# The stretch before block 0: the order of the first block's chain and of the table and weight work

## The chip, the cores and the metric

The kernel runs on one core of a Trainium2 chip. The metric is the device time of one execution in microseconds (us), as the median of several runs. Five engines take part: TensorE (PE in the profile, its weight loads PEld), VectorE (DVE), ScalarE (ACT), GpSimd (POOL) and SyncE (SP, which here only issues transfers). Each works through its own instructions in order and waits for semaphores that the others raise.

## What is computed

8192 tokens (32 sequences of 256) of width 128 go through one layer:

```python
h = pe[x]                                   # a row of the position table for each id, 1250 ids
h = h + attention(layernorm(h), W, b)       # chunks of 2 tokens, decaying state, within a sequence
h = h + experts(layernorm(h), Wg, W1, b1, W2, b2)

# experts: the two largest of 8 gate probabilities, made to sum to 1; every expert sees every token
for i in range(2):
    w_in = x * top_p[..., i:i + 1]
    h = gelu(einsum('btd,edf->ebtf', w_in, W1) + b1)      # 8 experts, 512 wide
    out = out + einsum('ebtf,efd->btd', h, W2) + b2_sum
```

## The kernel before

The tokens are cut into 16 blocks of 512 (four tiles of 128 tokens, two sequences). Since h, and with it q, k and v, depend on the id alone, the kernel computes a table of h, q, k, v for all 1250 ids once (10 tiles of 125 ids, each row 2 KB) and stores it in HBM in five pairs of tiles; from block 1 on, a block's rows are fetched from that table by four gathers on GpSimd's queue. Block 0 doesn't wait for the table: its h rows are gathered from the position table, and its q, k and v are computed directly.

The main loop (`body`) goes over 32 chunks of the hidden width for each block. In chunk c TensorE computes z (three passes with the high and low halves of w1 and x, `hidden`), VectorE multiplies z by the two gates (`scale`, the tile zs), ScalarE takes the gelu (g), GpSimd adds the two (`add`, tile s), and TensorE accumulates the second product eight chunks later (`mix`). Every fourth chunk the second product is split too (s_hi on ScalarE, s_lo on VectorE). In fixed chunks of block b the front of block b+1 is put in between: q and k turned, scores, attention factors (att), the residual h_mid, the norm, the turning of x (xT, x_hi, x_lo), logits, gates. In block 0, TensorE turns block 1's q after chunk 2, when the gathered rows of block 1 must be there.

Before block 0 all of this is done once for block 0 itself, and beside it stands the work on table and weights, with no planner: the order is the order written out on each engine.

- TensorE: fillers on the identity matrix (`keep_warm`), the transposes of the normalised table (`tab_turn`), block 0's q, k, v and scores, the table products into three PSUM banks in turn (`tab_rows`: a product waits until the bank of three tiles earlier has been emptied), attend, the turning of x, the logits. Before block 0 it waits for all eight experts' w1_lo.
- ScalarE: q, the table's turned tiles, the rounding of w1 to its high part (`w1_high`, w_hi in the rows), the emptying of the first four table tiles (`tab_rows`, L492), the normalising of block 0 (`normalise`, L425), x_hi and xT (`x_high`).
- VectorE: statistics, k, v, the attention factors, the low part of w1 by subtraction (`w1_low`, L551, w_lo in the rows), the residual (L586), the emptying of table tiles 4 to 9 with the bias (`tab_late`, L674), x_lo (L551), the two largest logits (`top_two`), the gates.
- GpSimd: reciprocal roots (`rstd_of`) and shifts (`shift_of`), the bias on table tiles 0 to 3 in two additions (`add_bias`, L361), the exponential of the second gate (`exps`), then the ids of block 1, a wait for all stores of the table, and the four gathers.
- SP: the loads; then the five pairs of table stores in order, each after its pair is complete.

Of the kernel before, what the change touches and what calls it, by code (L numbers as in the profile page):

```python
# [105 lines left out]
def build(nc, tok, pe, w_qkv, b_qkv, w_gate, w1, b1, w2, b2, between_d, within_d, ident_d, out, table_d, gate_d):  # L106
# [9 lines left out]
    with ctx:  # L116
# [5 lines left out]
        def sem(name):  # L122
            return ctx.enter_context(nc.semaphore(name))
# [87 lines left out]
            sem(n) for n in ("tab_psum", "tab_raw", "tab_ok", "tab_late_ok", "tab_stored"))  # L211
        w1_hi_ok, w1_lo_ok = sem("w1_hi_ok"), sem("w1_lo_ok")
        warmed = sem("warmed")
        cols_psum, cols_ok, b2_ok, b2_twice_ok, pool_consts = (
            sem(n) for n in ("cols_psum", "cols_ok", "b2_ok", "b2_twice_ok", "pool_consts"))

# [100 lines left out]
        def _(pool):  # L317
# [21 lines left out]
            def shift_of(a):  # L339
                pool.tensor_tensor(minus_mean[:], mean_var[:, :, 0], minus_one[:], ALU.mult).then_inc(minus_mean_ok, 1)  # L340
                pool.wait_ge(minus_mean_ok, a + 1)
                pool.wait_ge(rstd_ok, a + 1)
                pool.tensor_tensor(minus_shift[:], minus_mean[:], rstd[:], ALU.mult).then_inc(shift_ok, 1)  # L343

            def exps(a):
                pool.wait_ge(top_ok, a * TILES + TILES)
                pool.tensor_tensor(top_rel[:], top[:, :, 1], top[:, :, 0], ALU.subtract).then_inc(top_rel_ok, 1)
                pool.wait_ge(top_rel_ok, a + 1)
                pool.tensor_tensor(top_exp[:, 1], euler[:], top_rel[:], ALU.pow).then_inc(top_exp_ok, 1)

# [7 lines left out]
            def add_bias(j):  # L358
                pair = tab[:, j:j + TAB_STORE, D:]
                pool.wait_ge(tab_raw, j + TAB_STORE)  # L360
                pool.tensor_tensor(pair, pair, b_all[0:tab_p, :].rearrange("p (o d) -> p o d", o=1).broadcast_to(  # L361
                    [tab_p, TAB_STORE, 3 * D]), ALU.add).then_inc(tab_ok, 1)
# [16 lines left out]
            rstd_of(row_moments_ok, row_var_eps_ok, row_rstd_ok, 0)  # L379
            pool.wait_ge(const_in, 48)  # L380
            add_bias(0)
            add_bias(2)
            rstd_of(moments_ok, var_eps_ok, rstd_ok, 0)
            shift_of(0)
            exps(0)
            pool.wait_ge(ids_in, 16)
            take_ids(1)
# [24 lines left out]
        def _(act):  # L412
            b1_col = cols[:, ROW_B1:ROW_B2]

            def round_off(dst, src, done):
                act.activation(dst, src, ACT.Copy).then_inc(done, 1)  # L416
# [4 lines left out]

            def normalise(a, par):
                act.wait_ge(shift_ok, a + 1)
                for t in range(TILES):
                    act.activation(xn[:, t, :], h_mid[:, par, t, :], ACT.Identity, bias=minus_shift[:, t:t + 1],  # L425
                                   scale=rstd[:, t:t + 1]).then_inc(normed, 1)

            def x_high(a, par):
                act.wait_ge(xT_psum, a + 1)
                round_off(x_hi[:, par, :], even[:], x_hi_ok)  # L430
                act.activation(xT[:], even[:], ACT.Copy).then_inc(xT_ok, 1)

            def y_bias(b, par):
                act.wait_ge(mixed, b * CHUNKS + CHUNKS)
# [48 lines left out]
            def w1_high(experts):  # L483
                act.wait_ge(w1_in, 16)
                for e in experts:
                    part = slice(e * CHUNKS // EXPERTS, (e + 1) * CHUNKS // EXPERTS)
                    round_off(w1_hi[:, part], w1_raw[:, part], w1_hi_ok)

            def tab_rows(tiles):
                for j in tiles:  # L490
                    act.wait_ge(tab_psum, j + 1)
                    act.activation(tab[:, j, D:], tab_bank(j)[0:tab_p, 0:3 * D], ACT.Copy).then_inc(tab_raw, 1)  # L492

            w1_high(range(0, 4))
            tab_rows(range(0, 4))
            w1_high(range(4, EXPERTS))
            tab_rows(range(4, TAB_EARLY))
            normalise(0, 0)
            x_high(0, 0)
            act.wait_ge(b2_twice_ok, 1)  # L500
# [32 lines left out]
        def _(dve):  # L533
# [15 lines left out]
            def low(dst, full, hi, hi_ok, count, done):  # L549
                dve.wait_ge(hi_ok, count)  # L550
                dve.tensor_tensor(dst, full, hi.bitcast(F32), ALU.subtract).then_inc(done, 1)  # L551
# [40 lines left out]
            def top_two(a):  # L592
                for t in range(TILES):
                    dve.max(top[:, t, :], odd[:, t * EXPERTS:(t + 1) * EXPERTS]).then_inc(top_ok, 1)
# [71 lines left out]
            def w1_low(experts):  # L666
                for e in experts:
                    part = slice(e * CHUNKS // EXPERTS, (e + 1) * CHUNKS // EXPERTS)
                    low(w1_lo[:, part], w1_raw[:, part], w1_hi[:, part], w1_hi_ok, e + 1, w1_lo_ok)

            def tab_late(tiles):
                for j in tiles:
                    dve.wait_ge(tab_psum, j + 1)
                    dve.tensor_tensor(tab[:, j, D:], tab_bank(j)[0:tab_p, 0:3 * D], b_all[0:tab_p, :], ALU.add  # L674
                                      ).then_inc(tab_late_ok, 1)
# [8 lines left out]
            att_seq(0, 0)  # L684
            att_seq(0, 1)
            att_norm(0)
            w1_low(range(0, 4))
            residual(0, 0)
            statistics(0, 0)
            await_statistics(0)  # L690
            moments(moments_ok)
            tab_late(range(TAB_EARLY, TAB_EARLY + 2))
            tab_late(range(TAB_EARLY + 2, tab_tiles))
            w1_low(range(4, 6))
            low(x_lo[:, 0], even[:], x_hi[:, 0], xT_ok, 1, x_lo_ok)
            w1_low(range(6, EXPERTS))
            await_logits(0)
            top_two(0)
            low(w2_lo[:], w2_sb[:, SPLIT_CHUNKS.start:SPLIT_CHUNKS.stop:SPLIT_CHUNKS.step, :], w2_hi[:], w2_hi_ok, 1, w2_lo_ok)
            gates(0)  # L700

# [40 lines left out]
        def _(te):  # L742
# [49 lines left out]
            def x_turn(a):  # L792
                if not first(a, 2):
                    te.wait_ge(o_ok, a - 1)
                te.wait_ge(normed, a * TILES + TILES)
                turn(even, lambda t: xn[:, t, :], xT_psum)

            def logit(a):
# [23 lines left out]
            def hidden(b, par, c):  # L822
                if not (first(b) and c < ZBUFS):
                    te.wait_ge(zs_ok, b * CHUNKS + (c - ZBUFS + 1))
                passes(z[c % ZBUFS][:], w1_hi[:, c, :], w1_lo[:, c, :], x_hi[:, par], x_lo[:, par]).then_inc(z_ok, 1)
# [17 lines left out]
            def keep_warm(n):  # L843

                for _ in range(n):
                    te.matmul(acc[1][:, 0:P], ident[:], ident[:], start=True, stop=True)
# [28 lines left out]
            te.wait_ge(row_normed, TILES)  # L875
            te.wait_ge(cols_ok, 1)
            turn(even, lambda t: xn[:, t, :], row_xT_psum)
            keep_warm(8)

            te.wait_ge(wa_in, 32)  # L880
            te.wait_ge(row_xT_ok, 1)
# [5 lines left out]
            mm.then_inc(v_psum, 1)  # L887
            score(0, 0)
            score(0, 1)
            tab_turn(1)  # L890
            tab_turn(2)
            te.wait_ge(v_ok, 1)
            tab_rows(range(0, 4))
            attend(0, 0)
            tab_rows(range(4, tab_tiles))
            x_turn(0)
            logit(0)
            te.wait_ge(w1_lo_ok, EXPERTS)

            def body(b, par, rows_left=True, front_left=True):  # L900
                a, nxt = b + 1, 1 - par
                for c in range(CHUNKS):
                    if c == 0:
                        te.wait_ge(x_lo_ok, b + 1)
                    hidden(b, par, c)
                    if c >= LAG:
                        if c == LAG and first(b):
                            te.wait_ge(w2_lo_ok, 1)
                        mix(b, par, c - LAG)
                    elif not first(b):  # L910
                        mix(b - 1, nxt, CHUNKS + c - LAG)
                    if first(b) and c == 1:
                        spread_first_gates()
                    if c == PE_AT["yT"] and not first(b):
                        if front_left:
                            y_turn(b - 1, att_ok, a * TILES + 2)
                        else:
                            y_turn(b - 1, x_lo_ok, b + 1)
                    if front_left and c == PE_AT["q"] + first(b):
                        q_turn(a, nxt)  # L920
                    if front_left and c == PE_AT["k"] + first(b):
                        k_turn(a, nxt)
                    if front_left and c == PE_AT["scores0"]:
                        score(a, 0)
                    if front_left and c == PE_AT["scores1"]:
                        score(a, 1)
                    if front_left and c == PE_AT["attended"]:
                        attend(a, nxt)
                    if front_left and c == PE_AT["xT"]:
                        x_turn(a)  # L930
                    if front_left and c == PE_AT["logits"]:
                        logit(a)
                    if front_left and c == PE_AT["gate_rows"]:
                        gate_turn(a)
# [27 lines left out]
```

## Time and profile before

| | us |
|---|---|
| median of 3 runs | 933.89 |
| lowest, highest | 933.45, 934.09 |
| the profiled execution | 934.59 |
| its span, first to last instruction | 932.8 |

The profile is that one execution. Its times count from the start of the span; 1.8 us of the profiled execution lie outside it. Busy time of an engine leaves out the issuing of transfers and the waiting for semaphores; an instruction that has begun and stands waiting for access to memory counts as busy.

### The profile page before, as it was taken

The numbers are of one execution on the slowest core, as the hardware profiler recorded it, in microseconds if no ns is written. First come the engines' busy times: TensorE is split into PE (matmuls) and PEld (weight loads), VectorE is DVE, ScalarE is ACT, GpSimd is POOL, SyncE is SP. The second block draws the span as 40 slices with busy tenths as digits, with TensorE's granted clock in tenths as the row PEclk, the third lists the DMA queues.
The fourth block names the chain that finished last, engine by engine and source line by source line (L and its number), as shares of the span: only waits on it lengthen the run. The fifth ranks groups of instructions, "written<-read, shape, count | busy, mean of one in ns | idle before, by whom it ended". The sixth has DMA issues, their size and how long they took to land.

```text
span 932.8 us, 13847 instructions
## 1 busy us (share of the span) xinstructions
PE 896.6 (96%) x3502; PEld 603.7 (65%) x3502; DVE 889.1 (95%) x1261; ACT 710.0 (76%) x820; POOL 795.4 (85%) x703
## 2 busy tenths in 40 slices
PE   6678999999999999999999999999999999999998
PEld 5455666666666676666667666666766666666664
DVE  5789999999999999999999999999999999999995
ACT  2457878778786877878687887869788786888885
POOL 3467989989898998989899898989989899888985
PEclk9898999999999999999999999999999999999999
DMA  7720010201101010110101011010101102000000
GB/s 230 149 63 12 25 54 24 58 1 46 34 25 56 23 55 2 46 34 23 56 23 38 20 34 45 24 56 23 34 23 35 45 23 56 22 2 12 24 12 11
DMA packets 29141, 36.80 MB, mean 39 GB/s; under 512 B 10349, under 2 KB 20593, under 8 KB 29090
## 3 DMA queue, kind: packets, MB, share of 16 engines
q1 hardware_dynamic: 24162, 20.30, 7.6%
q0 software_dynamic: 4928, 15.99, 6.1%
q14 instruction: 40, 0.33, 0.1%
q8 instruction: 11, 0.18, 0.1%
HBM read 29.47 MB, written 6.82 MB: 39 GB/s over the span
## 4 chain that ended last, share of the span: by engine, by line
PE 59%; DVE 26%; issue 11%; POOL 1%; DMA 1%; DVEq 1%; ACT 0%; POOLq 0%; ACTq 0%
PE acc L840 23%; DVE zs L635 15%; PE z L745 9%; PE z L747 8%; PE z L746 8%; DVE s_lo L551 3%; PE acc L747 2%; PE acc L746 2%; PE acc L745 2%; PE even L752 1%; PE odd L803 1%; DVE att L562 1%; DVE stats L536 1%; DVE w_lo L551 1%; DVE att L579 1%
## 5 line engine op out<-in xcount | busy, mean ns | idle before, releaser
L355 POOL TENSOR_TENSOR tab_room<-g 128x512 f32<-128x512 f32 x512 | 673.8, 1336 | 66.7 <-ACT g L450 59.5
L450 ACT ACTIVATE g<-zs,cols 128x1024 f32<-128x1024 f32 x512 | 576.8, 1146 | 178.3 <-DVE zs L635 168.4
L635 DVE TENSOR_TENSOR zs<-z,w_raw 128x1024 f32<-128x1024 f32 x512 | 602.1, 1212 | 13.4 <-PE z L747 8.5
L840 PE MATMUL acc<-tab_room,w_sb 128*128 128x512 f32 x768 | 392.8, 594 | 0.0
L745 PE MATMUL z<-x_hi,w_hi 128*128 128x512 f32 x512 | 313.5, 612 | 10.3 <-DVE zs L635 9.3
L747 PE MATMUL z<-x_hi,w_lo 128*128 128x512 f32 x512 | 203.4, 397 | 0.0
L746 PE MATMUL z<-x_lo,w_hi 128*128 128x512 f32 x512 | 203.1, 397 | 0.0
L551 DVE TENSOR_TENSOR s_lo<-tab_room,s_hi 128x512 fp32r<-128x512 f32 x128 | 175.3, 1369 | 0.7 <-ACT s_hi L416 0.4
L840 PEld LDWEIGHTS acc<-tab_room,w_sb 128*128 128x128 f32 x768 | 145.3, 189 | 35.8 <-issue 1.7
L745 PEld LDWEIGHTS z<-x_hi,w_hi 128*128 128x128 f32 x512 | 97.7, 191 | 90.2 <-issue 55.2
L746 PEld LDWEIGHTS z<-x_lo,w_hi 128*128 128x128 f32 x512 | 98.0, 191 | 62.2 <-issue 55.8
L747 PEld LDWEIGHTS z<-x_hi,w_lo 128*128 128x128 f32 x512 | 96.9, 189 | 23.0
L416 ACT ACTIVATE s_hi<-tab_room 128x512 fp32r<-128x512 f32 x128 | 78.8, 616 | 2.0 <-PE acc L747 1.9
L329 POOL DMA_INDIRECT rows<-row_q_k_v_by_id,ids_now x60 | 62.7, 1044 | 10.0 <-issue 6.5
L745 PE MATMUL acc<-s_hi,w_hi 128*128 128x512 f32 x128 | 51.2, 400 | 2.5 <-DVE s_lo L551 2.5
L747 PE MATMUL acc<-s_hi,w_lo 128*128 128x512 f32 x128 | 51.2, 400 | 0.0
L746 PE MATMUL acc<-s_lo,w_hi 128*128 128x512 f32 x128 | 50.9, 398 | 0.0
L425 ACT ACTIVATE xn<-h_mid,minus_shift,rstd 128x128 f32<-128x128 f32 x64 | 26.2, 479 | 5.5 <-POOL minus_shift L343 5.5
L745 PEld LDWEIGHTS acc<-s_hi,w_hi 128*128 128x128 f32 x128 | 24.0, 188 | 9.5 <-DVE s_lo L551 2.3
L746 PEld LDWEIGHTS acc<-s_lo,w_hi 128*128 128x128 f32 x128 | 24.1, 188 | 6.1 <-issue 0.5
L747 PEld LDWEIGHTS acc<-s_hi,w_lo 128*128 128x128 f32 x128 | 24.0, 188 | 5.4
L335 POOL TENSOR_TENSOR var_eps<-mean_var,eps 128x4 f32<-128x4 f32 x17 | 3.4, 202 | 25.3 <-DVE mean_var L547 25.3
(112 smaller groups left out, 553.8 us busy)
## 6 DMA issues: line engine op xcount, KB each, us to landing
w_raw<-gate_by_token SPq DMA_DIRECT2D x15, 512.0 KB, 3.7
out_h<-w_raw SPq DMA_DIRECT2D x16, 256.0 KB, 2.6
row_q_k_v_by_id<-tab_room SPq DMA_DIRECT2D x5, 448.0 KB
w_raw<-in_L_ffn_W SPq DMA_DIRECT2D x1, 2048.0 KB, 8.4
rows<-row_q_k_v_by_id,ids_now POOLq DMA_INDIRECT x60, 3.4
tab_room<-in_L_tok_pe SPq DMA_DIRECT2D x2, 280.0 KB
row_q_k_v_by_id<-tab_room SPq DMA_DIRECT2D x5, 52.0 KB
gate_by_token<-gate_rows SPq DMA_DIRECT2D x15, 4.0 KB
```

The source lines that it names most:

```text
L329: pool.indirect_dma_start(out=dst, out_offset=None, in_=table, in_offset=bass.IndirectOffsetOnAxis(ap=ids_now[:, t:t + 1], axis=0)).then_i ...
L355: pool.tensor_tensor(s[:, c % SBUFS, :], g[:, c % ZBUFS, 0, :], g[:, c % ZBUFS, 1, :], ALU.add).then_inc(s_ok, 1)
L416: act.activation(dst, src, ACT.Copy).then_inc(done, 1)
L425: act.activation(xn[:, t, :], h_mid[:, par, t, :], ACT.Identity, bias=minus_shift[:, t:t + 1], scale=rstd[:, t:t + 1]).then_inc(normed, 1)
L450: act.activation(g[:, c % ZBUFS], zs[:, c % ZBUFS], ACT.Gelu, bias=b1_col[:, c:c + 1]).then_inc(g_ok, 1)
L536: dve.bn_stats(stats[:, t, :], src[:, t, :]).then_inc(done, 1)
L551: dve.tensor_tensor(dst, full, hi.bitcast(F32), ALU.subtract).then_inc(done, 1)
L635: dve.tensor_tensor(zs[:, c % ZBUFS], both, gate_all[:, par], ALU.mult).then_inc(zs_ok, 1)
L745: te.matmul(psum, w_hi, m_hi, start=start, stop=False)
L746: te.matmul(psum, w_hi, m_lo, start=False, stop=False)
L747: return te.matmul(psum, w_lo, m_hi, start=False, stop=stop)
L840: mm = te.matmul(acc[par][:], w2_sb[:, c, :], s[:, c % SBUFS, :], **ends)
```

## The change

The order before block 0 is changed on four engines, and some work moves between them.

- TensorE: the table transposes 1 and 2 stand where eight fillers stood, ahead of q. Three table products instead of four go ahead of attend. The wait for all of w1_lo before block 0 becomes one wait for each expert, ahead of its first chunk in block 0.
- ScalarE: table tiles 0 and 1 are emptied first, then one expert's w1 is rounded, then tiles 2 and 3, then the other seven experts. It normalises two of block 0's four tiles. xT is copied ahead of x_hi.
- VectorE: one expert's w1_lo instead of four ahead of the residual; it normalises the other two tiles of block 0, between table tiles 5 and 6; w1_lo of experts 1 and 2 ahead of x_lo, of expert 3 behind it, of experts 4 to 7 behind the two largest logits; it takes the difference of these (`top_rel`) in block 0.
- GpSimd: the second addition of the bias goes behind root and shift.

```diff
             def exps(a):
-                pool.wait_ge(top_ok, a * TILES + TILES)
-                pool.tensor_tensor(top_rel[:], top[:, :, 1], top[:, :, 0], ALU.subtract).then_inc(top_rel_ok, 1)
+                if not first(a):
+                    pool.wait_ge(top_ok, a * TILES + TILES)
+                    pool.tensor_tensor(top_rel[:], top[:, :, 1], top[:, :, 0], ALU.subtract).then_inc(top_rel_ok, 1)
                 pool.wait_ge(top_rel_ok, a + 1)
...
             add_bias(0)
-            add_bias(2)
             rstd_of(moments_ok, var_eps_ok, rstd_ok, 0)
             shift_of(0)
+            add_bias(2)
             exps(0)
...
             def normalise(a, par):
                 act.wait_ge(shift_ok, a + 1)
-                for t in range(TILES):
+                for t in range(TILES // 2 if first(a) else TILES):
...
             def x_high(a, par):
                 act.wait_ge(xT_psum, a + 1)
-                round_off(x_hi[:, par, :], even[:], x_hi_ok)
-                act.activation(xT[:], even[:], ACT.Copy).then_inc(xT_ok, 1)
+                if first(a):
+                    act.activation(xT[:], even[:], ACT.Copy).then_inc(xT_ok, 1)
+                    round_off(x_hi[:, par, :], even[:], x_hi_ok)
+                else:
+                    round_off(x_hi[:, par, :], even[:], x_hi_ok)
+                    act.activation(xT[:], even[:], ACT.Copy).then_inc(xT_ok, 1)
...
-            w1_high(range(0, 4))
-            tab_rows(range(0, 4))
-            w1_high(range(4, EXPERTS))
-            tab_rows(range(4, TAB_EARLY))
+            tab_rows(range(0, 2))
+            w1_high(range(0, 1))
+            tab_rows(range(2, TAB_EARLY))
+            w1_high(range(1, EXPERTS))
             normalise(0, 0)
             x_high(0, 0)
...
             att_norm(0)
-            w1_low(range(0, 4))
+            w1_low(range(0, 1))
             residual(0, 0)
             statistics(0, 0)
             await_statistics(0)
             moments(moments_ok)
             tab_late(range(TAB_EARLY, TAB_EARLY + 2))
+            dve.wait_ge(rstd_ok, 1)
+            for t in range(TILES // 2, TILES):
+                dve.tensor_scalar(xn[:, t, :], h_mid[:, 0, t, :], mean_var[:, t, 0:1], rstd[:, t:t + 1],
+                                  ALU.subtract, ALU.mult).then_inc(row_half_normed, 1)
             tab_late(range(TAB_EARLY + 2, tab_tiles))
-            w1_low(range(4, 6))
-            low(x_lo[:, 0], even[:], x_hi[:, 0], xT_ok, 1, x_lo_ok)
-            w1_low(range(6, EXPERTS))
+            w1_low(range(1, 3))
+            low(x_lo[:, 0], even[:], x_hi[:, 0], x_hi_ok, 1, x_lo_ok)
+            w1_low(range(3, 4))
             await_logits(0)
             top_two(0)
+            dve.wait_ge(top_ok, TILES)
+            dve.tensor_tensor(top_rel[:], top[:, :, 1], top[:, :, 0], ALU.subtract).then_inc(top_rel_ok, 1)
+            w1_low(range(4, EXPERTS))
             low(w2_lo[:], w2_sb[:, SPLIT_CHUNKS.start:SPLIT_CHUNKS.stop:SPLIT_CHUNKS.step, :], w2_hi[:], w2_hi_ok, 1, w2_lo_ok)
             gates(0)
...
-                te.wait_ge(normed, a * TILES + TILES)
+                te.wait_ge(normed, a * TILES + TILES // 2)
                 turn(even, lambda t: xn[:, t, :], xT_psum)
...
             turn(even, lambda t: xn[:, t, :], row_xT_psum)
-            keep_warm(8)
+            tab_turn(1)
+            tab_turn(2)
...
             score(0, 0)
             score(0, 1)
-            tab_turn(1)
-            tab_turn(2)
             te.wait_ge(v_ok, 1)
-            tab_rows(range(0, 4))
+            tab_rows(range(0, TAB_BANKS))
             attend(0, 0)
-            tab_rows(range(4, tab_tiles))
+            tab_rows(range(TAB_BANKS, tab_tiles))
+            te.wait_ge(row_half_normed, TILES // 2)
             x_turn(0)
             logit(0)
-            te.wait_ge(w1_lo_ok, EXPERTS)
...
                     if c == 0:
                         te.wait_ge(x_lo_ok, b + 1)
+                    if first(b) and c % (CHUNKS // EXPERTS) == 0:
+                        te.wait_ge(w1_lo_ok, c * EXPERTS // CHUNKS + 1)
                     hidden(b, par, c)
```

## Rows read from the trace of the kernel before

**Rows 1.** The page: busy us (share of the span) and instructions.

```profile
PE 896.6 (96%) x3502; PEld 603.7 (65%) x3502; DVE 889.1 (95%) x1261; ACT 710.0 (76%) x820; POOL 795.4 (85%) x703
```

**Rows 2.** Timeline of VectorE, later blocks: start, us, line, operation, out<-in, idle before.

```profile
198.17 0.69 DVE L551 TENSOR_TENSOR x_lo<-even,x_hi 128x512 fp32r<-128x512 f32 x1 [0.19 <-ACT xT L431]
...
253.06 0.69 DVE L551 TENSOR_TENSOR x_lo<-even,x_hi 128x512 fp32r<-128x512 f32 x1 [0.19 <-ACT xT L431]
```

**Rows 3.** Timeline of VectorE, 14 to 55 us.

```profile
14.22 1.37 DVE L646 TENSOR_SCALAR tab_xn<-tab_room,tab_mean_var,tab_rstd 125x128 f32<-125x128 f32 x5
...
31.62 0.38 DVE L547 BATCH_NORM_AGGREGATE mean_var<-stats 128x2 f32<-128x6 f32 x4
...
36.31 0.56 DVE L674 TENSOR_TENSOR tab_room<-z,b_all 125x384 f32<-125x384 f32 x1 [0.72 <-PE z L872]
...
42.97 0.16 DVE L609 TENSOR_TENSOR gate<-top_exp,odd 128x8 f32<-128x8 f32 x1
45.96 3.49 DVE L635 TENSOR_TENSOR zs<-z,w_raw 128x1024 f32<-128x1024 f32 x3 [2.83 <-ACT w_raw L420]
53.13 1.23 DVE L635 TENSOR_TENSOR zs<-z,w_raw 128x1024 f32<-128x1024 f32 x1 [3.68 <-PE z L747]
```

**Rows 4.** The chain of waits in order of time, 0 to 95 us: start, us, what.

```profile
15.01 1.79 PE acc L846 x16
...
24.44 5.64 DVE w_lo L551 x4
...
46.82 3.83 DMA rows<-row_q_k_v_by_id,ids_now
...
55.71 3.49 DVE s_lo L551
...
73.15 3.60 DVE s_lo L551
```

**Rows 5.** Timeline of GpSimd, 25 to 44 us.

```profile
25.30 4.24 POOL L361 TENSOR_TENSOR tab_room<-tab_room,b_all 125x768 f32<-125x768 f32 x2 [12.15 <-ACT tab_room L492]
...
32.37 1.02 POOL L337 TENSOR_TENSOR rstd<-var_eps,minus_half 128x4 f32<-128x4 f32 x1
...
42.94 1.06 POOL L329 DMA_INDIRECT rows<-row_q_k_v_by_id,ids_now  x1 [0.29 <-POOL ids_now L321]
```

**Rows 6.** Timeline of TensorE, 24 to 40 us.

```profile
24.92 0.88 PE L872 MATMUL z<-wa,tab_xnT 128*125 128x384 f32 x2 [1.34 <-ACT tab_room L492]
...
26.97 1.45 PE L872 MATMUL acc<-wa,tab_xnT 128*125 128x384 f32 x4
...
36.07 0.82 PE L752 MATMUL even<-ident,xn 128*128 128x128 f32 x4
38.07 1.06 PE L803 MATMUL odd<-wa,xT 128*128 128x8 f32 x8 [1.18 <-ACT xT L431]
```

**Rows 7.** Timeline of ScalarE, 22 to 38 us.

```profile
22.21 2.18 ACT L416 ACTIVATE w_hi<-w_raw 128x512 fp32r<-128x512 f32 x4
...
33.87 1.65 ACT L425 ACTIVATE xn<-h_mid,minus_shift,rstd 128x128 f32<-128x128 f32 x4 [5.47 <-POOL minus_shift L343]
36.93 0.60 ACT L416 ACTIVATE x_hi<-even 128x512 fp32r<-128x512 f32 x1 [1.42 <-PE even L752]
```

**Rows 8.** Windows: length, busy by engine (instructions), TensorE's granted clock, DMA share, GB/s.

```profile
12.00:16.00 4.00, 2.83 (x22) 2.30 (x22) 3.65 (x16) 1.39 (x3) 1.07 (x2) 1.00 0.96 310
...
30.00:39.00 9.00, 5.23 (x18) 3.24 (x18) 7.11 (x20) 3.68 (x7) 1.59 (x4) 0.81 0.85 264
...
36.00:37.00 1.00, 0.89 (x5) 0.58 (x3) 0.69 (x2) 0.07 (x1) 0.00 (x0) 0.74 0.94 344
...
50.60:53.30 2.70, 2.60 (x9) 2.21 (x10) 0.17 (x1) 1.45 (x2) 0.48 (x2) 0.50 0.00 0
```

**Rows 9.** Transfers by line: size of each, median us from issue to landing.

```profile
out_h<-w_raw SPq DMA_DIRECT2D x16, 256.0 KB, 2.6
```

**Rows 10.** VectorE's line 551 by form: ns least/median/most, first and last start.

```profile
L551 DVE TENSOR_TENSOR s_lo<-tab_room,s_hi x128: 681/1295/3599, 55.7 to 922.1; 128x512 fp32r<-128x512 f32 x128
```

More of the change, by code:

```diff
@@ L213, in build @@
         warmed = sem("warmed")
+        row_half_normed = sem("row_half_normed")
         cols_psum, cols_ok, b2_ok, b2_twice_ok, pool_consts = (
```

## The prediction

> **What bounds the kernel now.** I read the page's busy shares first, then the chain of waits, then each engine's timeline up to 56 us, and last the windows with clock and bytes. VectorE is busy 95% of the span [rows 1]. From block 2 on everything repeats with one period: the same subtraction for x_lo stands at 198.17 and at 253.06 us, 54.89 us apart [rows 2], with VectorE full. The change touches nothing in that loop, so it can only move the moment at which the loop gets going; what it saves there should reach the end whole. So I look for what lets block 0 run. VectorE's fourth scaling of block 0 (chunk 3) starts at 53.13, after 3.68 us of idling for TensorE [rows 3]; TensorE had been standing at the turning of block 1's q until the gathered rows of block 1 landed, 46.82 + 3.83 = 50.65 us [rows 4]. The four gathers start at 42.94 on GpSimd [rows 5], behind GpSimd's exponential for the gates and behind a wait for the whole q, k, v table to be stored. Two chains therefore meet at 53.13. The gate chain makes the first three scalings possible at 45.96 (3.49 us, done at 49.45 [rows 3]). The gather chain lets the fourth go. Today the gather chain is later by 3.68 us, and its start is set by the gate chain through GpSimd's order.
>
> **The change part by part, as clock times of the profiled run.**
>
> *Before q.* The eight fillers on TensorE run 15.01 to 16.80 [rows 4]; q follows. They give way to six table transposes, which were behind the scores; four transposes take at most 0.86 us in a row shown (36.07 to 36.93 [rows 6, 7]). The last two need VectorE's last normalised table tile, 14.22 + 1.37 = 15.59 [rows 3], so q starts near 15.95: 0.85 us sooner. Bounds: nothing, and 1.2 us (if it starts with that tile). ScalarE's copies of those transposes come after qT in its order as before, so they hold nothing up.
>
> *Attention.* The attention factors are ready at 24.44 [rows 4], now 23.6. TensorE's attend stood behind the fourth table product, which waited 1.34 us (until 24.92) for ScalarE to empty a bank, because ScalarE did four w1 roundings first, 2.18 us from 22.21 [rows 6, 7]. Now only three products go ahead of it and need no emptied bank. Attend itself runs from the end of that product to 26.97 [rows 6], about 1.35 us and its tail, so it ends at 25.1. The residual then stood at 30.08 behind four w1 subtractions, 5.64 us [rows 4]; one of them is left ahead of it and ends before 25.1 (0.68 us at least, [rows 10] for the same form). So the residual moves by 5.0 us. Statistics and moments follow unchanged: mean and variance, at 31.62 + 0.38 = 32.00 [rows 3], come at 27.0, the reciprocal root, 32.37 + 1.02 [rows 5], at 28.4, the shift, two short steps on (33.83 today, where ScalarE begins [rows 7]), at 28.85.
>
> *Normalising.* VectorE now takes two of four tiles when the root is there: two at about 0.28 us (five such cost 1.37 [rows 3]), done at 29.0. ScalarE takes the other two at 0.41 us each (four cost 1.65 [rows 7]). But ScalarE is late: its fourth table copy needs a product that now follows attend (25.85), ends at 26.3, and then seven w1 roundings of 0.545 us [rows 7] stand in front: 30.1, and 30.95 with the two tiles. TensorE's last table product needs VectorE's copy of tile 6, which now stands behind the normalising: 29.0 + 0.56 [rows 3], then 0.7 us, 30.25, so ScalarE is the last. The turning of x moves from 36.07 [rows 6] to 30.95, 5.1 us; 1.2 us more was to be had had ScalarE been free.
>
> *Logits and gates.* Turning 0.86 us, xT copied first (0.6 us, as x_hi's copy [rows 7], which is no longer ahead of it), logits 1.06 us [rows 6]: 33.4. VectorE meanwhile does x_lo (needs x_hi, 32.95) and one subtraction, 34.25, then the maxima (0.35) and the difference, 0.2 us on VectorE instead of GpSimd: 34.85. Now comes the price of the order: before the gates VectorE has four subtractions (2.6 us) and the one for w2 (1.21, estimated as twice 0.6). GpSimd's exponential, 1.0 us, runs beside them. In the trace, four such subtractions beside two GpSimd additions took 5.64 us instead of 2.6 [rows 4, 5], each engine standing while the other had its turn. So I let the exponential cost VectorE its 1.0 us: gates at 34.85 + 2.6 + 1.0 + 1.2 + 0.6 = 40.25, against 42.97 + 0.16 = 43.13 [rows 3]. That is 2.9 us sooner; 3.9 if they do not collide. The way from gates to the first scaling is 2.83 us today (43.13 to 45.96): scalings from 43.1, three of them to 46.6.
>
> *Gathers.* GpSimd leaves the exponential near 36.5 instead of 42.5, so the wait for the stored table now decides, and it is late. The stores go out in pairs of tiles and in order; the second pair waits for GpSimd's second addition of the bias, which is moved behind the shift: 28.85 + 1.65 (two took 4.24 with one subtraction of 0.7 and 0.25 us of standing in it [rows 5]) = 30.5. VectorE's last tile is done at 31.0, so from 30.5 the remaining four pairs (each 125 x 2 rows of 2 KB; together 2.05 MB) go back to back. In the stretch where they go today the DMA moves 264 GB/s with gaps, 344 in its best microsecond [rows 8]; I take 300: 6.8 us (6.0 to 7.8). For start and completion I take what a store of 256 KB leaves of its 2.6 us [rows 9] after 0.85 us of data: 1.8. Together 39.1 (38.3 to 40.1), gathers at 39.2 instead of 42.94: 3.7 us sooner (2.8 to 4.6). The page DMA: Bandwidth & Descriptors of the Trainium skill (Anatomy of one DMA) reckons a transfer at a fixed 2.0 us and its bytes at 436 GB/s; by that estimate these pairs take 2.0 + 4.7 = 6.7 us instead of my 8.6, and the gathers go 5.6 us sooner. The trace does not agree so far: its best microsecond of this store is 344 GB/s.
>
> *Sum.* From the first gather to the fourth scaling 53.13 - 42.94 = 10.2 us are unchanged, so it starts at 49.4, and the third scaling is done at 46.6, 2.8 us before it is needed: the gate chain is covered by the gather chain, and would cost only beyond that. Removing 3.7 us: span 932.8 to 929.1; the profiled execution took 934.59, so 930.9. The median of the runs shown, 933.89, is 0.7 below it: **930.2 us**. The w1 subtractions taken apart by expert cost nothing: TensorE's chunks 0 to 3 need the first, 4 to 7 the second, all long done. The other moved table copies lie in VectorE's idle time.
>
> **The rivals.** 0.2% (1.9 us) is about what a measurement can tell from no change.
>
> *Block 0 runs better too.* In block 0 two subtractions for s_lo take 3.49 and 3.60 us [rows 4] where the least of 128 is 0.68 and the median 1.30 [rows 10]: they stand up to 2.9 us behind GpSimd's additions. Where the two engines' turns fall depends on their relative start, and the gates now come 0.8 us later relative to the gathers than today. If one such wait falls away: 930.2 - 2.8 = 927.4. Against it: the first three scalings still end well before the gathered rows are there, and what follows those rows keeps its order.
>
> *The stores drain faster than they do today.* At 344 GB/s and half of the 1.8 us they end at 30.5 + 6.0 + 0.9 = 37.4; the gathers go 5.4 us sooner, the fourth scaling at 47.7, still behind the third: 928.5. For it: they now go back to back with no gap between pairs. Against it: only one microsecond of nine came to that rate. The page's 436 GB/s, above, would give 928.3.
>
> *Most of it is given back.* Either one more wait of 2.8 us in block 0, which gives 933.0, or TensorE's clock. Where TensorE had stood before the turning of block 1's q it was granted 0.50, its 1.2 GHz level, while the stretch before q has 1.00, 2.4 GHz [rows 8]. If without the eight fillers the clock fell there, the 3.6 us of q, k, v and scores would double and the first 0.85 us be lost; the whole chain down to the stores hangs on it, so 930.2 + 4.4 = 934.6, no change. The skill's page TensorE: Matmul & The Clock Gate (Part 1: The HAM clock gate) has the clock follow how busy the array has lately been, which speaks against taking fillers out. The trace bears it out for the long stall alone: before q TensorE kept 1.00, and the transposes that come in for the fillers leave no gap behind them.
>
> *Slower: the store queue becomes the bound.* SP waits for the second pair in order, with three pairs behind it. If the second bias addition ended not at 30.5 but after 34.2, the gathers would start later than 42.94, each microsecond costing one; if GpSimd stood behind VectorE's copies, normalising and subtractions until 36 it would be 1.7 us slower, 935.6. For it: the two engines do hold each other up [rows 4, 5]. Against: between 28.85 and 31.0 VectorE does no such subtraction, and GpSimd's root ran its 1.02 us beside VectorE's table copies today.
>
> *Nothing reaches the end* because the transfer was hidden anyway: against it stands the chain, which runs through the gathers.
>
> **How the numbers follow.** The forecast, 929.2 to 931.2 by its own bounds: 0.57. Better block 0: 0.15. Faster stores: 0.06. Given back or no effect, 932.1 to 935: 0.16. Slower: 0.06. The first three are faster by over 0.2%: 0.78; the fourth is within 0.2%: 0.16; the last slower: 0.06. The range takes in the better cases and reaches to the given-back one at its single wait: 926.8 to 933.1.
>
> **What would show it.** In the changed profile: q at about 16.0; attend straight after the attention factors, ending near 25; ScalarE's two tiles of xn ending near 31 behind its w1 roundings, and no wait of ScalarE for the shift; gates near 40; SP's second pair at 30.5 and the stores ending near 39; GpSimd's gathers released by the store, near 39; chunk 3's scaling near 49.4, and VectorE idle again just before it. Later x_lo subtractions should stand 3.7 us earlier in each block. It is wrong if the gathers start later than 41, if the scaling of chunk 3 is released by something other than the gathered rows, or if the distance from it to block 3's x_lo changes by over a microsecond.

## The result and the profile after

| | before | after |
|---|---|---|
| median of 7 runs, us | 933.89 | 937.84 |
| lowest to highest | 932.28 to 935.0 | 937.03 to 940.6 |
| the profiled execution, and its span | 934.59, 932.8 | 937.71, 935.9 |

The ratio is 1.0046 [1.0031, 1.0061]: slower, where the prediction had 930.2 us and faster. The page of after, answering [rows 1], shows no engine with noticeably more work (VectorE 1.6 us less, GpSimd 0.4 us more); VectorE has three instructions more (two normalised tiles and the difference of the logits):

```profile
span 935.9 us, 13823 instructions
...
PE 893.8 (95%) x3486; PEld 601.0 (64%) x3486; DVE 887.5 (95%) x1264; ACT 709.1 (76%) x818; POOL 795.8 (85%) x702
```

Two questions follow: did the chain before block 0 gain what was predicted, and where did the time go? First the chain, engine by engine. VectorE's timeline of after, 28 to 55 us (columns as in [rows 2], against [rows 3, 4]):

```profile
28.82 0.60 DVE L701 TENSOR_SCALAR xn<-h_mid,mean_var,rstd 128x128 f32<-128x128 f32 x2 [0.51 <-POOL rstd L338]
...
34.56 2.49 DVE L557 TENSOR_TENSOR w_lo<-w_raw,w_hi 128x512 fp32r<-128x512 f32 x4
...
38.52 0.16 DVE L615 TENSOR_TENSOR gate<-top_exp,odd 128x8 f32<-128x8 f32 x1
43.02 3.48 DVE L641 TENSOR_TENSOR zs<-z,w_raw 128x1024 f32<-128x1024 f32 x3 [4.34 <-ACT w_raw L422]
51.40 1.23 DVE L641 TENSOR_TENSOR zs<-z,w_raw 128x1024 f32<-128x1024 f32 x1 [4.90 <-PE z L760]
...
54.32 1.91 DVE L557 TENSOR_TENSOR s_lo<-tab_room,s_hi 128x512 fp32r<-128x512 f32 x1
```

TensorE's timeline of after, 15 to 50 us (against [rows 6]):

```profile
15.83 1.09 PE L896 MATMUL odd<-xT,wa 128*128 128x512 f32 x2
...
24.97 0.39 PE L802 MATMUL odd<-rows,att 128*128 128x128 f32 x2
...
31.07 0.63 PE L765 MATMUL even<-ident,xn 128*128 128x128 f32 x4 [0.16 <-ACT xn L427]
...
38.73 3.62 PE L831 MATMUL acc<-ident,gate 128*128 128x128 f32 x16 [3.48 <-DVE gate L615]
...
48.97 1.12 PE L765 MATMUL even<-ident,rows 128*128 128x128 f32 x4 [5.86 <-DMA rows<-row_q_k_v_by_id,ids_now]
```

GpSimd's timeline of after, 25 to 43 us (against [rows 5]), and behind it the chain of waits of after between SP's second pair and the gathers:

```profile
27.76 1.02 POOL L338 TENSOR_TENSOR rstd<-var_eps,minus_half 128x4 f32<-128x4 f32 x1
...
29.18 1.92 POOL L363 TENSOR_TENSOR tab_room<-tab_room,b_all 125x768 f32<-125x768 f32 x1
34.72 1.40 POOL L351 TENSOR_TENSOR top_exp<-euler,top_rel 128x4 f32<-128x4 f32 x1 [3.62 <-DVE top_rel L710]
...
41.22 1.06 POOL L330 DMA_INDIRECT rows<-row_q_k_v_by_id,ids_now  x1 [4.72 <-DMA row_q_k_v_by_id<-tab_room]
```

```profile
31.12 0.31 SPq L304
...
36.60 3.85 DMA row_q_k_v_by_id<-tab_room
```

The early chain did what was worked out for it. The turning of x moved from 36.07 to 31.07, the gates from 42.97 to 38.52, and the gathers are now released by the stored table. But the gathers gained only 1.72 us (42.94 to 41.22), and the fourth scaling the same, 1.73 (53.13 to 51.40). Block 0 itself then ran better: its s_lo took 1.91 us instead of the 3.49 of [rows 4]. So later blocks did begin earlier. VectorE's timeline of after, against [rows 2]:

```profile
249.15 0.69 DVE L557 TENSOR_TENSOR x_lo<-even,x_hi 128x512 fp32r<-128x512 f32 x1 [0.19 <-ACT xT L437]
...
305.55 0.69 DVE L557 TENSOR_TENSOR x_lo<-even,x_hi 128x512 fp32r<-128x512 f32 x1 [0.19 <-ACT xT L437]
```

The first row stands 3.91 us ahead of 253.06 in before. The second is 56.40 us behind the first, where [rows 2] have 54.89. From here on the loop itself is slower, which the prediction had excluded. The same ten blocks as windows, columns as in [rows 8], before and then after:

```profile
253.06:802.37 549.31, 542.30 (x2132) 365.45 (x2131) 543.01 (x750) 435.99 (x501) 492.49 (x431) 1.00 0.11 34
```

```profile
249.15:805.53 556.38, 543.34 (x2132) 364.99 (x2131) 545.32 (x750) 435.97 (x501) 493.60 (x431) 1.00 0.11 33
```

With the same instructions, and TensorE's clock granted in full (2.4 GHz) in both, these ten blocks take 7.07 us longer. That closes the account: -3.91 up to block 4's x_lo, +7.07 over ten blocks, -0.06 behind them, +3.1 in all, the difference of the spans. The loss comes once in two blocks (periods 56.40, 54.91, 56.37, 54.89, 56.38, 54.87, 56.36 ...), and two blocks are one turn of the loop that VectorE runs. What stands in the slow blocks? VectorE's timeline where the loop jumps back, in before and then in after, and VectorE's waits of after from 260 to 760 us (sum, times, longest):

```profile
268.11 4.61 DVE L635 TENSOR_TENSOR zs<-z,w_raw 128x1024 f32<-128x1024 f32 x4
272.63 1.03 DVE L551 TENSOR_TENSOR s_lo<-tab_room,s_hi 128x512 fp32r<-128x512 f32 x1
```

```profile
264.20 4.60 DVE L641 TENSOR_TENSOR zs<-z,w_raw 128x1024 f32<-128x1024 f32 x4
269.57 1.64 DVE L557 TENSOR_TENSOR s_lo<-tab_room,s_hi 128x512 fp32r<-128x512 f32 x1 [0.76 <-issue]
...
381.27 1.24 DVE L557 TENSOR_TENSOR s_lo<-tab_room,s_hi 128x512 fp32r<-128x512 f32 x1 [1.10 <-issue]
```

```profile
DVE s_lo L557 <- issue: 4.7, 5, 1.1
```

In before, s_lo follows the scaling without a gap. In after there is a gap of 0.76 to 1.10 us, five times, once a turn, put down to "issue": the engine waited for nothing that the profile shows. They sum to 4.7 us. The s_lo behind each then takes 7.18 us over the five, not 5 x 1.03 = 5.15, another 2.0, presumably because it starts late and so stands longer behind GpSimd's additions. Together 6.7 of the 7.07.

An engine that waits for no semaphore may be waiting for its instructions. The page of either kernel lists 40 packets, 0.33 MB, on an instruction queue (q14). The packet records in the trace give their times; these are the starts of the 8 KB pieces within one turn, us:

```
before              379.34  381.73  384.12  426.51  474.03
after               376.87  379.54  381.94  425.29  472.98
```

So instructions are fetched again on every turn, the first three pieces 2.4 to 2.7 us apart just as VectorE's loop jumps back (that they are VectorE's, the experiments show). In before that is no less so, and costs nothing visible.

The trace also records VectorE's branch and register instructions, which the timelines leave out. In after the branch that closes a turn stands at 375.61 and the next instruction of the loop at 378.64, 3.03 us later. Five instructions of the loop then begin, the last at 378.96, but the sixth, s_lo, only at 381.27. In before the way from the branch to the loop is as long (378.03 to 381.11), but two scalings from ahead of the branch keep VectorE busy meanwhile, and s_lo follows the first scaling of the loop without a gap.

### The profile page after: what moved, and what is told of

Same layout as the page of the kernel before. It is cut to its first block, busy times and chain, and to the rows that moved or that the text cites. A ratio compares the mean times of both kernels' runs of the same rounds, so it can differ in the third digit from the quotient of the medians.

```text
span 935.9 us, 13823 instructions
## 1 busy us (share of the span) xinstructions
PE 893.8 (95%) x3486; PEld 601.0 (64%) x3486; DVE 887.5 (95%) x1264; ACT 709.1 (76%) x818; POOL 795.8 (85%) x702
## 4 chain that ended last, share of the span: by engine, by line
PE 60%; DVE 24%; issue 12%; DMA 1%; POOL 1%; DVEq 1%; SPq 1%; ACT 0%; ACTq 0%; POOLq 0%
PE acc L853 23%; DVE zs L641 15%; PE z L758 9%; PE z L760 8%; PE z L759 8%; DVE s_lo L557 3%; PE acc L760 2%; PE acc L759 2%; PE acc L758 2%; PE even L765 1%; PE odd L816 1%; DVE att L568 1%; DVE stats L542 1%; DVE att L585 1%; DVE h_mid L592 1%
```

## The experiments

Theory A (position): only the place of the loop in VectorE's program counts. The three added instructions moved the loop's head against the edge of a piece, so that s_lo, a few instructions into the loop, now lies behind the edge and waits for the next piece. Theory B (phase): starting earlier shifted VectorE against GpSimd or the fetches. For A, instructions without work are put at the head of VectorE's program; each writes a scratch column that nothing reads. Theory S, on the start: the table's stores, not the gate chain, now bound it.

**Three idle instructions in the kernel before.** Nothing else of the change is in it.

```diff
+        pad = sb("pad", [P, 16])
...
+            for n in range(3):
+                dve.memset(pad[:, n:n + 1], 0.0)
             for n, half in enumerate(TAB_HALVES):
```

> The kernel before, with nothing changed but three stores of zero to a scratch tile, put at the head of VectorE's program where VectorE waits 4.8 us for its first table tile. They shift all of VectorE's later instructions by three places, which is the number that the change adds on VectorE ahead of the loop. Theory A (position): the loss of the changed kernel, 1.49 us in each of five loop turns, comes from where the loop's head lies in VectorE's program, so it comes here too: 933.9 + 7.5 = 941.4 us, with VectorE idle 0.8 to 1.1 us for no recorded reason behind the first scaling of blocks 4, 6, 8, 10 and 12. Theory B (phase): the loss comes from the changed relative start of the engines in block 0, so nothing is lost here: 933.9 us.

Measured: 936.87 us (933.53 to 938.97) against 932.46 for before beside it, 1.0045 [1.0031, 1.0058], about the ratio of the change. VectorE's timeline has the same gap at the same place; behind it the window of the same ten blocks:

```profile
271.85 1.73 DVE L552 TENSOR_TENSOR s_lo<-tab_room,s_hi 128x512 fp32r<-128x512 f32 x1 [0.66 <-issue]
...
383.01 0.69 DVE L552 TENSOR_TENSOR s_lo<-tab_room,s_hi 128x512 fp32r<-128x512 f32 x1 [0.57 <-issue]
```

```profile
251.56:804.40 552.84, 541.43 (x2132) 364.22 (x2131) 543.47 (x750) 435.84 (x501) 493.90 (x431) 1.00 0.11 34
```

Five gaps sum to 3.1 us. A turn loses 1.4 where s_lo then takes 1.73, and about 0.3 where it takes 0.69. The ten blocks take 3.53 us more than in before, half of the 7.07 of the change. So the size is well below what A expected, and that the two ratios agree is in part chance: the change's is its loss less its gain ahead of the loop. B, by which nothing should change, falls.

**Six idle instructions in the kernel before**, `range(6)` in the same edit.

> The kernel before with six stores of zero at the head of VectorE's program: the loop's head moves three places further than with three. Position theory, with its mechanism (the piece that holds the loop's head ends a few instructions behind it, and the next piece comes 2.4 us later): now even the first scaling of the loop lies behind that edge, so its 1.1 us no longer cover the second piece. The stall moves from behind the first scaling to ahead of it and grows from 0.6 to about 1.7 us in each of five turns: 8.5 us more than the kernel before, and up to 12 where additions of GpSimd are met as well. If three places more change nothing (the same stall as with three, some 4 us in all), the edge isn't where I take it to be.

Measured: 941.41 (938.42 to 943.76) against 933.43, 1.0073 [1.0047, 1.0099]. The edge moved ahead of the first scaling of the loop, and the gap is larger:

```profile
380.80 3.47 DVE L636 TENSOR_TENSOR zs<-z,w_raw 128x1024 f32<-128x1024 f32 x3
386.02 1.23 DVE L636 TENSOR_TENSOR zs<-z,w_raw 128x1024 f32<-128x1024 f32 x1 [1.75 <-ACT g L451]
```

The profile names ScalarE's g, but the one needed here was done at 381.46; a wait for instructions appears here under the last semaphore it finds. Of the loop's instructions, the first two begin at 383.61 and 383.72, the third only at 385.94. So two run ahead of the gap where with three idle instructions five did (380.66 to 381.23): three more put ahead, three fewer before the edge. Five such gaps make 9.3 us, and the ten blocks take 7.8 more than in before:

```profile
254.42:811.51 557.09, 541.77 (x2132) 364.04 (x2131) 541.50 (x750) 436.38 (x501) 491.56 (x431) 1.00 0.11 33
```

**Twelve idle instructions in the kernel before**, `range(12)`.

> The kernel before with twelve stores of zero: its loop's head then lies exactly where the one of the changed kernel with nine lies. Theory A: no stall, 933.9 us, or up to 1 us less if the kernel before loses a little at the loop's turn that doesn't show as idle time. Theory B: 933.9 us. It is the partner of the changed kernel with nine, so that the prologue alone can be read from the two: A expects them 3.5 to 3.9 us apart, B expects the changed one 4 us slower.

Measured: 933.07 (931.34 to 935.86) against 932.46, 1.0000 [0.9987, 1.0014]. Of the page's DMA queues (packets, MB, share), before and then this kernel:

```profile
q14 instruction: 40, 0.33, 0.1%
```

```profile
q14 instruction: 15, 0.12, 0.0%
```

25 packets, five turns of five pieces, are gone: nothing is fetched on this queue between 267.07 and 847.02 us. Only VectorE's program was changed, so these were VectorE's instructions. From the branch to the next instruction of the loop it is 0.31 us (377.94 to 378.25). Yet it is no faster than before (the ten blocks take 549.23 us, there 549.31), so where the gap is hidden the fetch costs nothing.

**Nine idle instructions in the changed kernel**, `range(9)`: the whole change, with the loop in the place of the kernel above.

> The changed kernel with nine such stores of zero at the head of VectorE's program. Theory A: the loop's head is moved off the bad place (its fetched piece then holds some hundred instructions instead of about five), the five stalls go, and the 7.5 us with them: 937.8 - 7.5 = 930.3 us. Theory B: 937.8 us, as the order of the work and its start are the same.

Measured: 930.86 (929.51 to 933.06) against 932.46, 0.998 [0.9967, 0.9994]. No refetch, no gap, periods 54.85 to 54.96:

```profile
54.37 1.58 DVE L558 TENSOR_TENSOR s_lo<-tab_room,s_hi 128x512 fp32r<-128x512 f32 x1
...
373.49 4.60 DVE L642 TENSOR_TENSOR zs<-z,w_raw 128x1024 f32<-128x1024 f32 x4
378.02 1.03 DVE L558 TENSOR_TENSOR s_lo<-tab_room,s_hi 128x512 fp32r<-128x512 f32 x1
```

The same reordering starts as early as after and does not lose it again: B falls here too. The same kernel a second time:

> The changed kernel with nine stores of zero once more, as the partner of the next two on the same chip: 2 to 3 us below the kernel before.

930.6 (928.94 to 932.77) against 933.27, 0.9973 [0.9962, 0.9984]. The profiled execution has span 929.6, 2.0 more than the first one's 927.6, and they part in block 0:

```profile
53.37 3.48 DVE L558 TENSOR_TENSOR s_lo<-tab_room,s_hi 128x512 fp32r<-128x512 f32 x1
```

Its gathers were even 0.35 us earlier (40.73). Where the turns of VectorE and GpSimd fall in block 0 is thus worth about 2 us, and differs between executions of one kernel.

**The change without its two moves onto VectorE.** ScalarE normalises all four tiles and GpSimd takes the difference; VectorE's program has its old length ahead of the loop; TensorE's waits are put back to match.

```diff
-                for t in range(TILES // 2 if first(a) else TILES):
+                for t in range(TILES):
...
-            dve.wait_ge(rstd_ok, 1)
-            for t in range(TILES // 2, TILES):
-                dve.tensor_scalar(xn[:, t, :], h_mid[:, 0, t, :], mean_var[:, t, 0:1], rstd[:, t:t + 1],
-                                  ALU.subtract, ALU.mult).then_inc(row_half_normed, 1)
...
-            dve.tensor_tensor(top_rel[:], top[:, :, 1], top[:, :, 0], ALU.subtract).then_inc(top_rel_ok, 1)
```

> The changed kernel without the two moves of work to VectorE: ScalarE normalises all four tiles of block 0 and GpSimd takes the difference of the two largest logits, as in the kernel before; all the rest of the new order stays. VectorE's program has its old length ahead of the loop. Theory A: no stall in the loop; the turning of x comes 0.9 us later than in the changed kernel and the gates about 1.5 us later, both of which the stored table hides (gathers at 41.2 us as in the changed kernel): 930.5 us. Theory B: the prologue is as early as in the changed kernel, so the same loss as there: 937 to 938 us.

Measured: 931.11 (929.48 to 933.43) against 932.46, 0.9974 [0.9962, 0.9987]. It refetches in every turn (q14: 40 packets) and has no gap. The two moves that were to help the chain are those that made the loop slow, and are not needed for the gain.

**The second bias addition last**, in the changed kernel with nine idle instructions, to see whether the stores bound the start.

```diff
             shift_of(0)
-            add_bias(2)
             exps(0)
+            add_bias(2)
```

> The changed kernel with nine stores of zero, and the second addition of the bias put behind the exponential: the doubled cost. Nothing of the chain to the gates waits for it; only the stores of the second pair and of the three behind it do. Theory S: the second pair goes out near 38.2 instead of 31.0 us, the gathers start 7.2 us later, near 48.3, and all of it reaches the end: 938 us. Rival (the gates' chain is the bound and the gathers have room): the delay is partly hidden, under 934 us.

Measured: 937.2 (936.53 to 939.43) against 933.43, 1.0048 [1.0025, 1.0071]. GpSimd's timeline:

```profile
37.26 2.02 POOL L364 TENSOR_TENSOR tab_room<-tab_room,b_all 125x768 f32<-125x768 f32 x1
...
49.12 1.06 POOL L331 DMA_INDIRECT rows<-row_q_k_v_by_id,ids_now  x1 [9.24 <-DMA row_q_k_v_by_id<-tab_room]
```

The addition 8.3 us later than in the kernel with the idle instructions alone (29.00), the gathers 8.0 later (41.08), the time 6.3 later: theory S holds, though 1.7 us of the delay did not reach the end.

**The second bias addition first**, back in its old place ahead of root and shift, run twice.

```diff
             add_bias(0)
+            add_bias(2)
             rstd_of(moments_ok, var_eps_ok, rstd_ok, 0)
             shift_of(0)
-            add_bias(2)
```

> The changed kernel with nine stores of zero, and the second addition of the bias put back ahead of root and shift, as in the kernel before. Theory S (the stored table is the bound of the start): the second pair's store goes out at 28.4 instead of 31.0 us, the transfers then run through from about 29.3, 2.56 MB, and end near 38, the gathers start at 40.1 instead of 41.1 though root and gates come 1.0 us later: 929.9 us against 930.9, and this would be the best version. Rival (the gates' chain is the bound): root, gates and all that follows come 1.0 us later, 931.9 us.

> The same with the second addition of the bias ahead of root and shift. Theory S (the stored table bounds the start): 1.0 to 1.6 us below its partner, since the gathers started 1.6 us earlier in the profile shown although that execution's q came 0.9 us later. Rival (the two are alike, the lower median was chance of the chip): within 0.5 us of its partner.

Measured: 930.63 (928.39 to 931.02), 0.9962 [0.9949, 0.9976], and the second time 929.95 (929.11 to 931.24), 0.9969 [0.9957, 0.998], beside 930.6 for the kernel with idle instructions alone. The gathers come at 39.44 and 40.32, against 41.08 and 40.73. That they help the time is not settled; the intervals overlap. TensorE's q in the first of them, and in the kernel with idle instructions alone:

```profile
15.90 1.94 PE L900 MATMUL odd<-xT,wa 128*128 128x512 f32 x2
```

```profile
15.66 1.09 PE L900 MATMUL odd<-xT,wa 128*128 128x512 f32 x2
```

The passes took nearly twice as long; over 16 to 20 us the granted clock was 0.69 there and 1.00 here. Everything up to the attention factors came about 1.5 us later for it, which may hide part of what the earlier addition gives.

**Both without idle instructions**: no moves onto VectorE, and the bias addition in its old place.

> No scratch stores: the new order without the two moves of work to VectorE, so that the loop's head lies where it did, and with the second addition of the bias ahead of root and shift. Position theory: no stall in the loop. Theory S: gathers near 39 us. Together about as fast as the one ahead of it, 3 to 4 us below the kernel before; if the moves to VectorE are worth their microsecond in the chain to the gates, up to 1 us slower than that.

Measured: 930.22 (929.02 to 930.52) against 933.27, 0.9966 [0.9951, 0.998]: faster than before and after, neither of which has idle instructions either. It owes the change the moved weight work and table copies alone.

## Why the prediction was wrong

*The step that failed:* "The change touches nothing in that loop, so it can only move the moment at which the loop gets going; what it saves there should reach the end whole." No line of the loop was touched, but three instructions were added ahead of it on the same engine. That moved its head against an edge of the fetched pieces, and the loop lost 7.07 us over ten blocks. Three idle instructions alone gave the same gap and half of that loss, nine more in the changed kernel took it away, and leaving out the added three did too. What stays inferred is where exactly the edge lies: that it moves from behind s_lo (before), to ahead of s_lo (three more), to ahead of the first scaling (six more) is read from the order of the recorded instructions and from the gaps, not from addresses. The page Runtime: NRT & Kernel Launch of the Trainium skill (Instruction fetch mechanics) has a taken branch whose target is outside the two pages held stop execution until that page is fetched, and gives 256 instructions to a block of 16 KiB. The trace agrees on the branch: the next instruction came 3.03 us behind it with the fetch and 0.31 without. By the page's size, as an estimate, an 8 KB piece holds 128 instructions, and VectorE's loop, 313 as compiled, fits three pieces if it starts early in one and else needs four. The trace has five pieces a turn, one more than that; why stays open. The trace adds that VectorE itself stood only where the edge came a few instructions behind the loop's head.

*The gather chain* was right in its order and off by half in size: 1.72 us sooner, not 3.7. SP's second pair went out at 31.12, not 30.5, as the bias addition took 1.92 instead of 1.65 and began 0.33 later (+0.6). The stores landed at 36.60 + 3.85 = 40.45, 9.33 us behind that, not 8.6 (+0.7), and the first gather began 0.77 behind the landing, where 0.1 was allowed (+0.65). The rival of faster stores falls, with its 37.4. That the gain would be small stood in the trace of before: by its semaphore records the last store landed there at 40.92, only 0.47 us later than the 40.45 of after. The stores behind the second bias addition began later than there (it ended at 29.54 [rows 5], now at 31.10) and drained faster. The gathers of before began 2.02 us behind that landing, of which 0.77 are needed as in after; the other 1.25 and the 0.47 make the 1.72. The prediction never set its 8.6 us against the stores of before.

The page DMA: Bandwidth & Descriptors of the Trainium skill (Anatomy of one DMA) fits its figures to a single transfer on GpSimd's path. Its estimate of 6.7 us, which the prediction applied to these eight transfers of SP, would have them land at 31.12 + 6.7 = 37.8; the measured 40.45 decides against that use.

*Attention, norm and x.* q at 15.83 (15.95), attend's end at 25.36 (25.1), the root at 28.78 (28.4), the turning at 31.07 (30.95). ScalarE's timeline shows why not earlier, as forecast, seven roundings ahead of its two tiles (against [rows 7]):

```profile
26.42 3.73 ACT L418 ACTIVATE w_hi<-w_raw 128x512 fp32r<-128x512 f32 x7
30.06 0.87 ACT L427 ACTIVATE xn<-h_mid,minus_shift,rstd 128x128 f32<-128x128 f32 x2
```

*Gates.* They came at 38.68, not 40.25: the four subtractions took 2.49 us and the exponential 1.40, so the collision fell on GpSimd (+0.4), not on VectorE (+1.0). Still the first scaling stood at 43.02, as forecast (43.1), by two misses that cancel: from gates to scaling took 4.34 us, not 2.83. TensorE had stood for 3.48 us and then spread the gates in 3.62 us. The window:

```profile
39.00:42.50 3.50, 3.50 (x18) 3.46 (x18) 0.00 (x0) 0.71 (x2) 1.06 (x1) 0.52 0.03 12
```

Its granted clock was 0.52, near the 1.2 GHz level. The gate chain stayed covered by the gather chain: VectorE idles 4.90 us for it, not 2.8.

*The rivals.* "Block 0 runs better too" came true in the profiled execution, and gave 2.2 us: 3.91 at block 4 against 1.72 at the gathers. It does not come in every execution, as the kernel run twice shows. Two of the prediction's own signs of being wrong stood in the start too: gathers later than 41, and 2.2 us less from chunk 3's scaling to block 3's x_lo. The clock rival did not come in the profiled execution (q at 1.09 us), but in five of the eight profiles without the fillers q's passes took 1.92 to 1.94, and in one of four with them q was late (18.11). Over 16 to 20 us the granted clock was 0.64 to 0.75 in those five and 1.00 in the other three, so part of that stretch ran at the 1.2 GHz level that the prediction feared. The Trainium skill's page TensorE: Matmul & The Clock Gate (Part 1: The HAM clock gate), which has the clock follow how busy the array has lately been, agrees with the low clock behind the 3.48 us stall; whether the fillers decide the one at q was not tried by itself. "Slower" happened, but not by the store queue, whose mechanism is real (the bias addition last) and was not met here.

*What the change is worth with the loop in place:* ratios 0.998, 0.9973 and 0.9974 in three comparisons, 1.4 to 2.7 us, about what gathers 1.72 us sooner would give.

## What to carry to other kernels

A loop that the change does not touch can still change: count the instructions that an edit adds or removes ahead of a loop on each engine, and look for one gap per turn, labelled "issue" or put down to something long done. Before judging a small reordering by its time, run it with a few idle instructions ahead of the loop (and run the old kernel with them too). Of a stored table that is read back, the time from the last store's issue to the first read's start was 36.60 to 41.22 here, and belongs in the sum. When the stores of the old kernel land is on its trace, and bounds what an earlier read can gain unless they land earlier too.

## What was not expected of the hardware

- An instruction queue refetched VectorE's loop in 8 KB pieces, five a turn and some 2.4 us apart at the jump, or not at all, by a difference of a few instructions ahead of it: 40 packets or 15. Over five turns and the same work it cost nothing where it was hidden, 3.5 us (in the changed kernel 7.1) with three more instructions, and 7.8 with six more.
- A gap of about 0.6 us can cost 0.3 or 1.4: the late s_lo took 0.69 us in some turns and 1.73 in others, presumably as GpSimd's additions fell.
- The loss where two engines hold each other up does not fall on a fixed one: four w1 subtractions lost 3 us (5.64 instead of 2.6) beside additions of table tiles [rows 4, 5], and nothing beside the exponential, which took 1.40 instead of 1.0.
